# Folding the output projection of a single-head attention into its value projection

### What is the reference?

```python
def _L1_cond_ref(x, cond, ...):
    x_in = x
    h = film(rmsnorm(x, norm1_w), cond, film1_w, film1_b)
    Q = h @ q_w + q_b
    K = h @ k_w + k_b
    V = h @ v_w + v_b
    scores = jnp.einsum('bnd,bmd->bnm', Q, K) * D ** (-0.5)
    attn = jax.nn.softmax(scores, axis=-1)
    out = jnp.einsum('bnm,bmd->bnd', attn, V)
    x = x_in + (out @ proj_w + proj_b)
    x_in = x
    h = film(rmsnorm(x, norm2_w), cond, film2_w, film2_b)
    h = jax.nn.gelu(h @ mlp_w1 + mlp_b1, approximate=False) @ mlp_w2 + mlp_b2
    return x_in + h
```

### What does the change do?

In the setup, once a core, TensorE transposes `v_w` and multiplies it with `proj_w`. ScalarE spreads `v_b` over the columns of a tile, and TensorE multiplies that with `proj_w` too. VectorE writes the first product over `v_w` in `w_l1` and adds the second, a row that is the same in every partition, to `proj_b`. The two setup tiles reuse `mod_rows`. A new semaphore, `wvp_ready`, holds back the users of both. The softmax rows sum to 1, so attention over these values gives the projected output, bias included. A group's step `a1` becomes empty, and its `o1` is one product with the operands swapped, which gives tokens in partitions. VectorE's add of `v_b` is gone. All four order strings and the bank string are replaced. Only the first line of TensorE's order is shown for them.

```diff
--- before.py
+++ after.py
@@ -110,7 +110,7 @@
 def mid_steps():
     return (mlp_steps(0) + norm_steps(2)
             + [Step("qk1", 0, ["q1", "k1"], ["q1", "k1"]), Step("v1", 0, ["v1"], ["v1"]), Step("A1", 0, ["A1"], []),
-               Step("E1", 0, [], ["A1"]), Step("T1", 0, ["T1"], ["T1"]), Step("a1", 0, ["a1"], ["a1"]),
+               Step("E1", 0, [], ["A1"]), Step("T1", 0, ["T1"], ["T1"]), Step("a1", 0, [], []),
                Step("o1", 0, ["o1"], ["o1"])]
             + mlp_steps(1))
 
@@ -153,7 +153,7 @@
 
 PIECES = [(0, e, 20) for e in range(0, B * NK3, 20)] + [(1, e, 32) for e in range(0, D, 32)]
 
-STEPS = {SETUP: [Step("cond", 0, [], []), Step("mod0", 0, [], []), Step("mods", 0, ["mods"], ["mods"]), Step("modt", 0, ["modt"], ["modt"]), Step("w3", 0, ["w3_0"], ["w3_0"]), Step("w3", 1, ["w3_1"], ["w3_1"])],
+STEPS = {SETUP: [Step("cond", 0, [], []), Step("mod0", 0, [], []), Step("mods", 0, ["mods"], ["mods"]), Step("modt", 0, ["modt"], ["modt"]), Step("wvt", 0, ["wvt"], ["wvt"]), Step("wvp", 0, ["wvp"], ["wvp"]), Step("w3", 0, ["w3_0"], ["w3_0"]), Step("w3", 1, ["w3_1"], ["w3_1"])],
          EDGES: [Step("edges", p, [], []) for p in range(len(PIECES))] + [Step("adj", 0, ["adj"], ["adj"])]}
 for _g in range(NG):
     STEPS.update({FRONTS[_g]: front_steps(SIZES[_g]), MIDS[_g]: mid_steps(), BACKS[_g]: back_steps(SIZES[_g]), ENDS[_g]: end_steps()})
@@ -167,35 +167,35 @@
 ORDERS = {
     "PE": (
-        "AABsADCeABBCDABBDADDsDADCAAADBDADDAeAeDDDeABDADADDCABBDAADAABDDDACCDDAAsDeDDCDDDsABAACDBBDABDCDACAsA"
+        "AABsADCeABBCDABBDADDDADeCDADCCABADAADADDAeDBsDAABADDCAADDABDADCABDADDDAsDeDADDDseABBDADCDCBeACBAAADD"
...
 }
 BANK_OF = (
...
 )
@@ -376,10 +376,12 @@
         w_l2 = sb("w_l2", [D, 4, D])
         w3 = sb("w3", [D, 8, D])
         col = sb("col", [D, NROWS])
+        mod_rows = sb("mod_rows", [D, 4, D])
         condT = sb("condT", [D, 2, D])
-        mod_rows = sb("mod_rows", [D, 4, D])
         mod = sb("mod", [D, NMOD, B])
         bout3 = sb("bout3", [D, 1])
+        wvT = mod_rows[:, 0, :]
+        bvw = mod_rows[:, 1, :]
         qb3 = sb("qb3", [D, 2])
         ident = sb("ident", [D, D])
         ones = sb("ones", [D, D])
@@ -523,6 +525,7 @@
         mod_ready = sem("mod_ready")
         w3_ready = sem("w3_ready")
         small_ready = sem("small_ready")
+        wvp_ready = sem("wvp_ready")
         adjf_ready = sem("adjf_ready")
         adjw_ready = sem("adjw_ready")
         adj_summed = sem("adj_summed")
@@ -700,6 +703,8 @@
                     elif what == "qk1" or (what == "up" and k == (1, 0)):
 
                         i = 0 if what == "qk1" else 1
+                        if i == 0:
+                            pool.wait_ge(wvp_ready, 1)
                         pool.wait_ge(*P.drained(f"ln{2 + i}"))
                         row = rows1[:, i, :].unsqueeze(1).to_broadcast([D, P.n, D])
                         pool.tensor_tensor(w[g].mz[:, 0:P.n, :], w[g].mx[:, 0:P.n, :], row, ALU.add).then_inc(xb_ready.of(g), 1)
@@ -773,6 +778,11 @@
                     if what == "mod0":
 
                         act.wait_ge(col_ready, 1)
+                    elif what == "wvt":
+                        c = ROW["L1_cond_v_b"]
+                        act.wait_ge(*P.full("wvt"))
+                        act.activation(bvw[:, :], ident[:, :], ACT.Identity, scale=0.0, bias=col[:, c:c + 1])
+                        act.activation(wvT[:, :], P.bank("wvt")[:, tok(0)], ACT.Copy).then_inc(P.free_sem("wvt"), 1)
                     elif what == "mods":
                         act.wait_ge(*P.full("mods"))
                         act.activation(mod_rows[:, :, :].rearrange("p a d -> p (a d)"), P.bank("mods")[:, :], ACT.Copy).then_inc(P.free_sem("mods"), 1)
@@ -1038,6 +1048,7 @@
                         linear(P, "q1", [(w_l1[:, 0, :], w[g].mhT[:, :])], after=["ln2"])
                         linear(P, "k1", [(w_l1[:, 1, :], w[g].mhT[:, :])])
                     elif what == "v1":
+                        pe.wait_ge(wvp_ready, 1)
                         to_tokens(P, "v1", [(w[g].mhT, w_l1[:, 2, :])])
                     elif what == "A1":
                         banks_free(P, drained=["q1", "k1"], empty=["A1"])
@@ -1047,13 +1058,11 @@
                     elif what == "T1":
                         pe.wait_ge(*normed1.nth(g, 0))
                         turn(P, "T1", w[g].mprobs)
-                    elif what == "a1":
-                        banks_free(P, drained=["T1", "v1"], empty=["a1"])
+                    elif what == "o1":
+                        banks_free(P, drained=["T1", "v1"], empty=["o1"])
                         for b in range(P.n):
-                            ins = pe.matmul(P.bank("a1")[:, tok(b)], w[g].mv1[:, b, :], w[g].mprobsT[:, b, :], start=True, stop=True)
-                        ins.then_inc(P.full_sem("a1"), 1)
-                    elif what == "o1":
-                        to_tokens(P, "o1", [(w[g].moT, w_l1[:, 3, :])], after=["a1"])
+                            ins = pe.matmul(P.bank("o1")[:, tok(b)], w[g].mprobsT[:, b, :], w[g].mv1[:, b, :], start=True, stop=True)
+                        ins.then_inc(P.full_sem("o1"), 1)
                     elif what == "down":
                         to_tokens(P, "g1", [(w[g].mhid[:, c, :], w_down[:, 1, c, :]) for c in range(FF)], [b for b in (2 * k[1], 2 * k[1] + 1) if b < P.n],
                                   after=[f"f1_{c}" for c in range(FF)] if k[1] == 0 else [])
@@ -1173,6 +1182,14 @@
                             ins = pe.matmul(P.bank("mods")[strip(i), :], condT[:, 0 if m < 6 else 1, 0:32],
                                             w_mod[:, m:m + 4, :].rearrange("i k d -> i (k d)"), start=True, stop=True)
                         ins.then_inc(P.full_sem("mods"), 1)
+                    elif what == "wvt":
+                        pe.wait_ge(weights_in, 16 * NWEIGHTS)
+                        pe.wait_ge(*P.empty("wvt"))
+                        pe.transpose(P.bank("wvt")[:, tok(0)], w_l1[:, 2, :], ident[:, :]).then_inc(P.full_sem("wvt"), 1)
+                    elif what == "wvp":
+                        banks_free(P, drained=["wvt"], empty=["wvp"])
+                        pe.matmul(P.bank("wvp")[:, tok(0)], wvT[:, :], w_l1[:, 3, :], start=True, stop=True)
+                        pe.matmul(P.bank("wvp")[:, tok(1)], bvw[:, :], w_l1[:, 3, :], start=True, stop=True).then_inc(P.full_sem("wvp"), 1)
                     elif what == "modt":
                         banks_free(P, drained=["mods"], empty=["modt"])
                         for j in range(4):
@@ -1371,8 +1388,6 @@
                     elif what == "E1":
                         dve.wait_ge(*P.drained("A1"))
                         dve.reciprocal(w[g].msums[:, 2, 0:P.n], w[g].msums[:, 1, 0:P.n]).then_inc(rinv1_ready.of(g), 1)
-                    elif what == "a1":
-                        biased(P, "a1", w[g].moT, ROW["L1_cond_v_b"])
                     elif what == "o1":
                         dve.wait_ge(*xb_ready.nth(g, 0))
                         add(P, "o1", w[g].mx, w[g].mz)
@@ -1531,6 +1546,13 @@
                         dve.tensor_scalar(qb3[:, :], col[:, r:r + 2], DH3 ** -0.5, None, ALU.mult)
                         r = ROW["L3_cond_bout"]
                         dve.tensor_tensor(bout3[:, :], col[:, r:r + 1], col[:, r + 1:r + 2], ALU.add).then_inc(small_ready, 1)
+                    elif what == "wvp":
+                        dve.wait_ge(*P.full("wvp"))
+                        dve.wait_ge(rows_in, 32)
+                        dve.tensor_copy(w_l1[:, 2, :], P.bank("wvp")[:, tok(0)])
+                        dve.tensor_tensor(rows1[:, 0, :], rows1[:, 0, :], P.bank("wvp")[:, tok(1)], ALU.add).then_inc(P.free_sem("wvp"), 1)
+                        dve.wait_ge(*P.drained("wvp"))
+                        dve.sem_inc(wvp_ready, 1)
                     elif what == "w3":
                         dve.wait_ge(*P.full(f"w3_{k}"))
                         dve.tensor_copy(w3[:, 4 * k:4 * k + 4, :], P.bank(f"w3_{k}")[:, :].rearrange("p (a b) -> p a b", a=4)).then_inc(
```

More of the change, by code:

```diff
@@ L169 @@
     "PE": (
-        "AABsADCeABBCDABBDADDsDADCAAADBDADDAeAeDDDeABDADADDCABBDAADAABDDDACCDDAAsDeDDCDDDsABAACDBBDABDCDACAsA"
-        "CADBABCDCABACAMMMBAJeCsMMJBBBJMCMJJCCMJJBBeBJJJCCMBCBCBeBMJMBCBCJMJJCBMeCJCCJBBMJBCBMCMJCJBJCCMBJKCC"
-        "JKMJCKJJMSCKSKMMKMSKMSLLKSKLMKLLSMVSLLSLSLKKVKVSVLSKLSVKLVKSLKLLKVKVLVSVKLSLVKLVSKLVKSLSSKKTLLTSVTLT"
-        "TLUSSTTVSSUUTUUTTVbTVbTUUUTbTVbUUUVTVbUTVUVUVTVTTTUffTUTfUTTUUUfUUccfUUcddcdcdfdbfbbfccddfcdcbd"
+        "AABsADCeABBCDABBDADDDADeCDADCCABADAADADDAeDBsDAABADDCAADDABDADCABDADDDAsDeDADDDseABBDADCDCBeACBAAADD"
@@ L174 @@
+        "sCDsACDBACAMAeCBBsCAMMBABMJMCBBsJeJMMJJBMCCJBJBCJBCMCBJMCBCBJBMJBCJJBMCJMeCCBMJCBJCBBCJCJBJCCMCJMJCB"
+        "JMKMKJCKJJCKKMSSMMLKKSMMSKLSLKMLLMSLVSVLSVSKKLSSKLLKVKKLSVLVLLVSVKKVSLKVVLLVLLKKKSKSLVSKLKSKLLSVTSTT"
```

(25 more changed lines are left out.)

### Where does the old version spend its time?

One profiled execution on the slowest core, in us unless ns is written; L12 is line 12 of the kernel. 1 busy time (PEld: TensorE's weight loads), 2 busy tenths in 40 slices (PEclk: granted clock), 3 DMA queues, 4 the chain that ended last, 5 costly groups with the idle time before them and its releaser, 6 DMA issues.

```text
span 160.6 us, 4248 instructions; the slowest of 8 cores (159.3 to 160.6 us)
## 1 busy us (share of the span) xinstructions
PE 148.8 (93%) x1393; PEld 127.9 (80%) x1393; DVE 126.7 (79%) x463; ACT 119.0 (74%) x446; POOL 65.8 (41%) x122
## 2 busy tenths in 40 slices
PE   6999999799999999999999789899999989999792
PEld 6799999669989988899896766678677878787670
DVE  1668785499988999988789877876788887989961
ACT  3626997799758798756259999956999986961861
POOL 1241513296635555551361333152124141459830
PEclk9999999999999999999999999999999999999999
DMA  3988899910000000000000000000000000000002
GB/s 85 187 240 294 134 220 246 327 48 4 0 0 6 2 2 4 0 0 4 0 0 6 0 0 2 4 0 0 4 0 0 4 2 0 0 6 0 0 0 69
DMA packets 6461, 7.63 MB, mean 48 GB/s; under 512 B 547, under 2 KB 5464, under 8 KB 6440
## 3 DMA queue, kind: packets, MB, share of 16 engines
q1 hardware_dynamic: 6096, 7.14, 17.6%
q10 hardware_dynamic: 344, 0.22, 0.5%
HBM read 7.09 MB, written 0.26 MB: 46 GB/s over the span
## 4 chain that ended last, share of the span: by engine, by line
PE 58%; SPq 10%; DVE 9%; ACT 9%; DMA 7%; issue 3%; POOL 2%; DVEq 0%; POOLq 0%
SPq L596 10%; DMA adj<-in_mask_BxSxSx_ik 7%; PE bank L1010 5%; PE bank L1021 5%; PE bank L927 5%; ACT space L851 4%; PE bank L957 4%; PE bank L962 4%; PE bank L1004 3%; PE bank L1078 3%; PE bank L995 3%; PE bank L943 3%; PE bank L1145 3%; PE bank L1142 3%; PE bank L935 3%
## 5 line engine op out<-in xcount | busy, mean ns | idle before, releaser
L641 POOL TENSOR_TENSOR rstd<-veps,half 128x1 f32<-128x1 f32 x24 | 13.2, 548 | 37.6 <-DVE veps L1244 24.0
L689 POOL TENSOR_TENSOR space<-space,frinv 128x256 f32<-128x256 f32 x32 | 19.1, 613 | 18.4 <-DVE frinv L1284 18.1
L797 ACT ACTIVATE space<-bank,fnegmax 128x128 f32<-128x128 f32 x64 | 22.7, 379 | 3.8 <-DVE fnegmax L1279 3.8
L851 ACT ACTIVATE space<-bank,negmax 128x128 f32<-128x128 f32 x64 | 23.3, 425 | 0.6 <-DVE negmax L1387 0.5
L822 ACT ACTIVATE mhid<-bank,col 128x128 f32<-128x128 f32 x48 | 14.1, 368 | 9.4 <-PE bank L957 9.3
L943 PE MATMUL bank<-mhT,w_qkv 128*128 128x128 f32 x128 | 16.6, 278 | 1.4 <-ACT space L797 1.0
L943 PEld LDWEIGHTS bank<-mhT,w_qkv 128*128 128x128 f32 x128 | 15.2, 192 | 1.9 <-issue 1.5
L851 ACT ACTIVATION_READ_ACCUMULATOR space<-bank,negmax 128x1 f32 x64 | 16.7, 265 | 0.0
L957 PE MATMUL bank<-mhT,w_up 128*128 128x128 f32 x96 | 13.8, 279 | 0.4 <-DVE mhT L1257 0.2
L797 ACT ACTIVATION_READ_ACCUMULATOR space<-bank,fnegmax 128x1 f32 x64 | 13.9, 218 | 0.0
L803 ACT ACTIVATE space<-bank 128x256 f32<-128x256 f32 x32 | 11.1, 389 | 3.2 <-PE bank L1004 3.0
(11 more groups left out here) (185 smaller groups left out, 400.2 us busy)
## 6 DMA issues: line engine op xcount, KB each, us to landing
w_mod<-in_w_mod SPq DMA_DIRECT2D x1, 896.0 KB, 15.4
w_qkv<-in_w_qkv SPq DMA_DIRECT2D x1, 768.0 KB, 8.2
w_up<-in_w_up SPq DMA_DIRECT2D x1, 768.0 KB, 9.2
w_down<-in_w_down SPq DMA_DIRECT2D x1, 768.0 KB, 9.7
w_out<-in_L_cond_W_out SPq DMA_DIRECT2D x1, 512.0 KB, 11.6
w_l<-in_w_l SPq DMA_DIRECT2D x2, 256.0 KB, 8.5
w_raw<-in_w SPq DMA_DIRECT2D x1, 512.0 KB, 7.6
adj<-in_mask_BxSxSx_ik SPq DMA_DIRECT2D x1, 440.0 KB
```

Of the source, the lines that this page charges most:

```text
L641: pool.tensor_tensor(w[g].rstd[:, stat, 0:n], w[g].veps[:, stat, 0:n], half[:, 0:n], ALU.pow).then_inc(rstd_ready.of(g), 1)
L689: pool.tensor_tensor(p, p, wide(w[g].frinv[:, u, :], D), ALU.mult).then_inc(fnormed.of(g), 1)
L797: ins = act.activation(w[g].fprobs[:, u % NP, b, :], P.bank(("S", u))[:, tok(b)], ACT.Exp, bias=w[g].fnegmax[:, u, b:b + 1], accum_out=w[g ...
L851: ins = act.activation(w[g].probs[:, u % NP, i, :], P.bank(("A", u))[:, tok(i)], ACT.Exp, bias=w[g].negmax[:, u, i:i + 1], accum_out=w[g]. ...
```

### How fast was the old version?

| | |
|---|---|
| time, median of 3 runs | 161.93 us (161.89 to 162.86) |
| the profiled execution's own time | 162.41 us |
| its span, slowest core (the 8 cores: 159.3 to 160.6 us) | 160.6 us |
| TensorE matmul (PE) busy | 148.8 us, 93% |
| TensorE weight load (PEld), overlaps PE | 127.9 us, 80% |
| VectorE (DVE) busy | 126.7 us, 79% |
| ScalarE (ACT) busy | 119.0 us, 74% |
| GpSimd (POOL) busy | 65.8 us, 41% |
| chain that ended last: PE, SyncE's queue, DVE, ACT, DMA | 58%, 10%, 9%, 9%, 7% |
| granted TensorE clock of the cores | 0.996 to 1.000 |

### Faster or slower?

The kernel needs nearly the same time, 0.45% less.

| | before | after |
|---|---|---|
| time, median of 19 runs | 162.34 us (161.89 to 163.19) | 161.60 us (160.94 to 162.54) |
| ratio of after to before, 95% interval | | 0.9955 (0.9939 to 0.9971) |
| profiled execution: time; cores' spans | 162.41 us; 159.3 to 160.6 us | 161.15 us; 158.3 to 159.4 us |
| PE, DVE, ACT busy | 148.8, 126.7, 119.0 us | 149.0, 125.8, 120.1 us |
| median span of one core | 159.9 to 160.0 us | 159.1 us |

The gain is 0.45%, about 0.7 us. The last line takes every core of every run whose granted clock stayed at 0.985 or above, because in some executions a pair of cores ran at a clock of 0.83 and only the others can be compared; two of the experiments therefore have such a span and no ratio. For before it is the two sets of runs beside the experiments (70 and 150 cores), for after its own 19 runs (152 cores).

What follows compares the result with a forecast made beforehand. The prediction took TensorE to set the pace where the change acts. From 161.93 us it subtracted 0.2 us of net work and 0.6 us of shorter path, giving 161.1 us, with a range of 159.6 to 162.6 us.

Steps and rivals of the forecast that it cites:

- The net of about 0.2 us less work on TensorE: Four sequences each lose one product, 0.89 us less; the setup adds at most 0.67 us; net about 0.2 us less.
- The 0.6 us counted for the shorter path of a group: In a group, the residual add can start 0.93 us earlier; mostly covered by other sequences' work, so counted as 0.6 us.
- The up to 0.67 us that the setup adds to a full TensorE: In the setup, a transpose and two products at 0.22 us each, at most 0.67 us more, while TensorE is full.
- Seeing no direction in the new orders: Nearly every step shifts by a place or two; no direction seen, and it widens the range more than the sum.
- The risk that the new orders split ScalarE's exponentials from its Gelus once more: Strongest counter-case: this, or new gaps in TensorE's full stretch, costs about 1.5 us against the gain, ending at 162.6 us.

### Why the number held and the reason did not

**The measured outcome and its main cause.** The kernel became 0.45% faster (162.34 to 161.60 us, ratio 0.9955). The cause is the new order of the steps behind the second layer. With the old kernel, its projection not folded, and only this last quarter of the order strings and banks replaced, the ratio was 0.9946 (0.9913 to 0.9978). With the fold in place and the old last quarter put back it was 1.0046 (1.0003 to 1.0088). The fold, its setup and the new orders up to the end of the second layer together brought no gain: they moved a core's time by -0.1 us (159.2 to 159.1 us with the new end) or +0.3 us (159.9 to 160.2 us with the old end), and the kernel's by +0.1% or +0.5%.

**The forecast of 161.1 us, within 1%, held**, for 161.6 us was measured, and the kernel before itself came out at 162.34 us in more runs. The forecast gain was 0.8 us, the measured one 0.7 us. That these agree is luck: the sum counted 0.8 us for a fold that brought no gain, and nothing for the orders that brought all of it.

**The net of about 0.2 us less work on TensorE held roughly.** The mean of TensorE's busy time over the eight cores went from 148.92 to 148.79 us. As a term of the time it failed, for it was subtracted in full, and the removed work came back as idle time: from 90 to 105 us TensorE was idle for 2.4 us instead of 1.5 us.

**The 0.6 us counted for the shorter path of a group failed.** The path did become shorter: from the attention product to the residual add it takes 0.59 us instead of 1.53 us. But the kernel had little use for it. With the fold alone in the old orders, and no setup work at all, a core gained 0.4 us, though 0.89 us of products and four bias adds had gone. TensorE waited for softmax work of other groups instead, 1.32 us in place of 0.70 us between 94 and 100 us, and ScalarE was busy for 14.48 of 15 us from 90 to 105 us. The prediction called the stretch from 90 to 120 us "looser" because TensorE was idle there for 2.3 of 30 us. That ScalarE set the pace is the reading that fits these rows, though no run isolates it: before the change, on the slowest core, it was busy for 25.92 of 30 us in that stretch, and for 14.58 of 15 us in its first half.

**The up to 0.67 us that the setup adds to a full TensorE was sized too high.** Without the setup's transpose, products and copies the changed kernel took 159.1 us a core, the same as with them. On the core compared TensorE was 0.47 us ahead at 44 us, 0.13 us at 48 us and 0.01 us at the end. A busy share of 100% didn't mean that an added half microsecond had to be paid. Put in carelessly, the same steps were dear: with the fold in the old orders, and the setup at another place with a bank that was still in use, the kernel took 161.9 us a core instead of 159.9, and 1.03 us of that was one wait for the bank.

**Seeing no direction in the new orders failed, and is the step that matters.** The prediction let them widen the range and named them as a risk. They carried the gain. The tail of the profile held a hint: four of ScalarE's copies of transposed probabilities in a row, 2.06 us, stood in the chain that ended last, with TensorE waiting for them and time to spare on ScalarE 10 us earlier. The new end moves two of the eight transpose steps ahead. With it the last layer's attention products wait 0.45 us for copies instead of 1.11 us, and the row of four is off the chain. TensorE is idle for 0.2 instead of 1.1 us from 120 to 135 us, and for 3.8 (3.5 without the fold) instead of 4.1 us from the last product of the last layer's values to the end.

**The risk that the new orders split ScalarE's exponentials from its Gelus once more did not come about.** Both kernels load an activation table 12 times.

**What stays open.** Which of the moved steps in the new end is enough was not tried one by one, and its PSUM banks changed together with its orders; the bunch of copies is read from the chain, not isolated, and does not explain the idle time won from 120 to 135 us. The fold and the new orders ahead of the end were not separated with a clean place for the setup. The new orders with the projection unfolded took 163.8 us a core, but mostly since TensorE then waits at a step that is empty in the changed kernel (1.6 and 1.1 us), so this says little on either alone.

### What carries over to other kernels?

When a change comes with new orders for the whole program, read from the two traces where the time difference appears before asking why, and count what each kernel has done by then: here both reached the same step at 146 us, but one of them with 0.9 us of later work already behind it. Compare the idle time of the fullest engine by stage as well. Then cross the two parts at a point where both have issued the same steps; two such runs gave the cause at once. And where TensorE is idle in a stretch, look at which engine is busy beside it before counting a removed product or a shorter path there as a gain.

### What did the runs show of the hardware?

An activation table load costs ScalarE its own 1.28 us here and no more. The timeline of the kernel before (slowest core) shows one between an exponential's read and a Gelu:

```profile
102.18 0.28 ACT L851 ACTIVATION_READ_ACCUMULATOR space<-bank,negmax 128x1 f32 x1
102.48 1.28 ACT L822 ACT_TABLE_LOAD   x1
...
103.78 0.63 ACT L822 ACTIVATE mhid<-bank,col 128x128 f32<-128x128 f32 x2
```

From the end of the one (102.46) to the start of the other (103.78) it is 1.32 us. The Trainium skill, page "ScalarE: Activation LUTs", section "What ACT_TABLE_LOAD costs", gives about 1283 ns for the load, and the trace agrees. The page adds a drain of about 1380 ns, for 2.66 us in all. No such time stands beside this load, and the measured 1.32 us decides.

A step that can't start holds up everything that is issued behind it. With the attention product at a place where its input was not ready, TensorE stood for 1.6 us, although other groups' work was in its stream, and the kernel took 4.2% longer in all. By the Trainium skill, page "PSUM — Partial Sum Buffer", section "Engine vs sequencer instructions", matmuls start and complete in program order; the run agrees with this. It is why the order strings alone can move this kernel by as much as the fold was expected to bring.
